# Inverses of a chunked delta rule: by 16x16 blocks on VectorE, the block below them by products on TensorE

**Profile.** One profiled execution on the slowest core, in us unless ns is written; L12 is line 12 of the kernel. 1 busy time (PEld: TensorE's weight loads), 2 busy tenths in 40 slices (PEclk: granted clock), 3 DMA queues, 4 the chain that ended last, 5 costly groups with the idle time before them and its releaser, 6 DMA issues. The chain is left out here.

```text
span 1990.5 us, 44985 instructions
## 1 busy us (share of the span) xinstructions
PE 1158.4 (58%) x15803; PEld 948.9 (48%) x15803; DVE 1302.9 (65%) x3198; ACT 692.4 (35%) x1459; POOL 1001.6 (50%) x1251
## 2 busy tenths in 40 slices
PE   5877720450016877833332335599999246776785
PEld 4555520440015766732332324499999214544454
DVE  5778738779942434538778779745555457777874
ACT  4545420230002222211211210045555126766796
POOL 5475648508700000014343334688887578888741
PEclk7767665795555567656556567799999667888898
DMA  5232489484248263042200030022222211111000
GB/s 164 85 132 91 147 120 223 101 167 110 45 96 191 65 146 83 25 135 77 85 22 0 21 108 9 8 67 71 71 71 68 60 34 29 35 34 33 27 17 22
DMA packets 284964, 153.95 MB, mean 77 GB/s; under 512 B 171776, under 2 KB 250624, under 8 KB 284656
## 3 DMA queue, kind: packets, MB, share of 16 engines
q1 hardware_dynamic: 246512, 119.15, 23.8%
q0 software_dynamic: 8416, 17.25, 3.3%
q10 hardware_dynamic: 29856, 15.18, 3.1%
HBM read 91.16 MB, written 60.36 MB: 76 GB/s over the span
## 5 line engine op out<-in xcount | busy, mean ns | idle before, releaser
L1504 POOL DMA_INDIRECT tl_yk<-scratch_ys,slots x128 | 139.3, 1088 | 43.4 <-issue 40.6
L1345 DVE TENSOR_TENSOR ex_hid<-ex_hp,ex_b 128x512 f32<-128x512 f32 x135 | 93.4, 692 | 97.9 <-PE ex_hp L1395 97.9
L982 POOL MEMSET ao_mhalf<- 128x16 f32 x1 | 0.1, 116 | 295.6 <-POOLq L673 295.6
L1322 POOL DMA_INDIRECT ex_xin<-scratch_c,row_of x135 | 131.7, 976 | 33.2 <-issue 32.5
L1395 PE MATMUL ex_hp<-ex_xT,ex_w1s 128*128 128x128 f32 x1080 | 145.2, 279 | 4.8 <-POOL ex_w1s L1329 4.3
L1404 PE MATMUL ex_yp<-ex_w,ex_hT 128*128 x1080 | 144.5, 278 | 0.6 <-ACT ex_hT L1372 0.6
L1395 PEld LDWEIGHTS ex_hp<-ex_xT,ex_w1s 128*128 128x128 f32 x1080 | 133.8, 195 | 5.3 <-issue 5.3
L1404 PEld LDWEIGHTS ex_yp<-ex_w,ex_hT 128*128 128x128 f32 x1080 | 132.1, 193 | 1.6 <-issue 0.8
L1372 ACT ACTIVATE ex_hT<-ex_hid 128x512 f32<-128x512 f32 x135 | 85.2, 631 | 131.9 <-DVE ex_hid L1345 127.4
L761 PE MATMUL dr_UP<-dr_vb,dr_tT 32*32 32x32 f32 x2048 | 42.7, 230 | 143.9 <-DMA dr_kb<-scratch_kb 136.1
L665 PE MATMUL fi_F<-fi_toep,fi_vst 128*128 128x192 f32 x256 | 51.4, 349 | 126.2 <-DVEq L608 94.8
(11 more groups left out here) (308 smaller groups left out, 3652.6 us busy)
## 6 DMA issues: line engine op xcount, KB each, us to landing
fi_toep<-in_fir_pad SPq DMA_DIRECT2D x32, 384.0 KB, 3.6
scratch_ys<-ex_ys SPq DMA_DIRECT2D x135, 64.0 KB
fi_vwin<-scratch_v SPq DMA_DIRECT2D x16, 512.0 KB, 11.3
scratch_v<-di_vt SPq DMA_DIRECT2D x16, 256.0 KB, 2.2
scratch_vb<-di_vb SPq DMA_DIRECT2D x16, 256.0 KB, 2.1
scratch_k<-di_kt SPq DMA_DIRECT2D x16, 256.0 KB, 2.4
scratch_kb<-di_kb SPq DMA_DIRECT2D x16, 256.0 KB, 2.8
scratch_qT<-di_kq SPq DMA_DIRECT2D x16, 256.0 KB, 3.2
```

The costliest lines, as they stand in the source:

```text
L1322: pool.indirect_dma_start(out=xin[j % DEEP][:, :], out_offset=None, in_=tokens, in_offset=bass.IndirectOffsetOnAxis(ap=res["row_of"][:, j: ...
L1345: dve.tensor_tensor(hid[i % 2][:, :, :], h_ps[i % 2][:, :, :], by_channel, ALU.add).then_inc(hid_ready, 1)
L1504: pool.indirect_dma_start(out=yk[b % 2][:, n, t, :], out_offset=None, in_=scr["ys"], in_offset=bass.IndirectOffsetOnAxis(ap=res["slots"][: ...
```

**Timings so far.**

| what | us |
|---|---|
| median of 3 runs | 1986.33 |
| profiled execution, its own time | 1992.22 |
| profiled execution, its span | 1990.5 |
| FIR and inverses: first transfer of A issued | 277.78 |
| FIR and inverses: first step of VectorE's first solve | 315.25 |
| FIR and inverses: VectorE's four solves, busy in all, products and additions | 80.0 and 67.4 |
| FIR and inverses: last transfer of T issued | 569.22 |
| delta rule: first transfer of T issued | 574.57 |
| delta rule: first product of the preparation | 581.8 |

**Computes.**

```python
def _delta_rule_chunkwise(q, k, v, beta):      # CHUNK = 32, H = 4, DK = DV = 32
    ...
    v = v * beta[..., None]
    kb = k * beta[..., None]
    ...
    A = jnp.where(tri_strict, -(kbc @ jnp.swapaxes(kc, -1, -2)), 0.0)
    M = eye - A
    T = solve_triangular(M, jnp.broadcast_to(eye, M.shape), lower=True)
    u = T @ vc
    w = T @ kbc
    def step(S, inp):
        q_i, k_i, u_i, w_i = inp
        attn = jnp.where(causal, q_i @ jnp.swapaxes(k_i, -1, -2), 0.0)
        u_adj = u_i - w_i @ S
        o_i = q_i @ S + attn @ u_adj
        return (S + jnp.swapaxes(k_i, -1, -2) @ u_adj, o_i)
    ...
local_s = _fir(v_direct, fir_s)      # 3 taps
local_m = _fir(v_direct, fir_m)      # 15
local_l = _fir(v_direct, fir_l)      # 63
```

**Change tried.** The 32x32 inverse is cut into 16x16 blocks. VectorE inverts only the two blocks on the diagonal, for all sequences ahead of the FIR: 15 steps on two sets of 128 partitions with 8 blocks each. GpSimd has no solves any more. T in DRAM holds the two diagonal blocks alone. In the delta rule's preparation of each sequence they are loaded into a cleared tile, turned by a transpose of 32x32 blocks on VectorE, multiplied on TensorE with the block of A that lies below the diagonal, copied out by ScalarE, multiplied again, and added to the diagonal blocks by VectorE; u and w follow. The preparation's buffers become a ring of 3, and its products stand all in one place of the step.

```diff
--- before.py
+++ after.py
@@ fir_and_inverses @@
-        GP = 2
-        SHARE = BATCH // GP // 2
-        first = {"pool": 0, "dve": SHARE}
-        am = {e: [sb(f"am_{e}{m}", [P, CH, CH]) for m in range(2)] for e in ("pool", "dve")}
-        um = {e: [sb(f"um_{e}{m}", [P, CH, CH]) for m in range(2)] for e in ("pool", "dve")}
-        pr = {e: sb(f"pr_{e}", [P, CH * CH // 4 + CH]) for e in ("pool", "dve")}
+        HB = CH // 2
+        QUADS, QG = 2, 4
+        MATS = QG * 2
+        am, um = ([sb(f"{n}{q}", [P, QG, 2, HB, HB]) for q in range(QUADS)] for n in ("am", "um"))
+        pr = [sb(f"pr{q}", [P, MATS * (HB // 2) ** 2]) for q in range(QUADS)]
...
-        def matrices(eng, e, k):
-
-            g = first[e] + k
-            if k >= 2:
-                eng.wait_ge(solved[e], k - 1)
-            for b in range(GP):
-                for c in range(CPT):
-                    src = scr["A"][g * GP + b, c * CH:(c + 1) * CH, :].rearrange("i (x j) -> x i j", j=CH)
-                    p0 = b * 64 + c * 16
-                    eng.dma_start(am[e][k % 2][p0:p0 + 16, :, :], src).then_inc(mats_in[e][k % 2], 16)
+        SOLVED = 2 + 2 * (HB - 1)
+        def matrices(eng, q):
+            for g in range(QG):
+                for b in range(2):
+                    for k in range(2):
+                        src = scr["A"][(q * QG + g) * 2 + b, :, :].rearrange("(c k i) (x j) -> c k x i j", c=CPT, k=2, x=TPS * H)
+                        for c in range(CPT):
+                            p0 = b * 64 + c * 16
+                            eng.dma_start(am[q][p0:p0 + 16, g, k, :, :], src[c, k, :, :, k * HB:(k + 1) * HB]).then_inc(mats_in[q], 16)
...
-            matrices(sp, "dve", 0)
-            matrices(sp, "dve", 1)
+            for q in range(QUADS):
+                matrices(sp, q)
+            sp.wait_ge(prb, 1)
+            sp.dma_start(scr["probs"].rearrange("(t p) g -> p t g", p=P), PR[:, :, :]).then_inc(pw_out, 16)
+            sp.wait_ge(pw_out, 16)
+            sp.dma_start(pw[:, :, :], scr["probs"].rearrange("(w t) g -> w t g", t=WIN)).then_inc(pw_in, 16)
...
-            matrices(sp, "pool", 2)
-            matrices(sp, "dve", 2)
...
-            matrices(sp, "pool", 3)
-            matrices(sp, "dve", 3)
...
-        @block.gpsimd
-        def _(pool):
-            for m in range(2):
-                pool.sem_inc(mats_out["pool"][m], 16)
-            with pool.Fori(0, SHARE // 2) as j:
-                for m in range(2):
-                    chain = Chain(pool, pown, 2 * j + m, SOLVE, waits=pool_waits)
-                    solve(pool, "pool", chain, m, j)
...
-            solve_group(0)
+            every = lambda a: a[:, :, :, :, :].rearrange("p g k a b -> p (g k) a b")
+            for q in range(QUADS):
+                dve.memset(um[q][:, :, :, :, :], 0.0).then_inc(stepped[q], 1)
+            for q in range(QUADS):
+                dve.wait_ge(stepped[q], 1)
+                dve.memset(every(um[q]).rearrange("p m a b -> p m (a b)")[:, :, 0:HB * HB:HB + 1], 1.0).then_inc(stepped[q], 1)
+                dve.wait_ge(mats_in[q], 16 * QG * 2 * 2 * CPT)
+            for j in range(HB - 1):
+                n, m = j + 1, HB - 1 - j
+                prod = lambda q: pr[q][:, 0:MATS * n * m].rearrange("p (g a b) -> p g a b", g=MATS, a=n)
+                for q in range(QUADS):
+                    dve.wait_ge(stepped[q], 2 * j + 2)
+                    dve.tensor_tensor(prod(q), every(um[q])[:, :, 0:n, j:j + 1].to_broadcast([P, MATS, n, m]),
+                                      every(am[q])[:, :, j + 1:, j].unsqueeze(2).to_broadcast([P, MATS, n, m]), ALU.mult).then_inc(stepped[q], 1)
+                for q in range(QUADS):
+                    dve.wait_ge(stepped[q], 2 * j + 3)
+                    dve.tensor_tensor(every(um[q])[:, :, 0:n, j + 1:], every(um[q])[:, :, 0:n, j + 1:], prod(q), ALU.add).then_inc(stepped[q], 1)
...
-            for k in range(1, SHARE):
-                solve_group(k)
...
+            for b in range(BATCH):
+                act_e.dma_start(vwin[:, b, :, :], bass.AP(tensor=scr["v"].tensor, offset=b * (SEQ + WIN) * D,
+                                                          ap=[[D, P], [WIN * D, NWIN], [1, D]])).then_inc(win_in, 16)
+            for q in range(QUADS):
+                act_e.wait_ge(stepped[q], SOLVED)
+                act_e.dma_start(scr["T"][q * QG:(q + 1) * QG].rearrange("g p n -> p g n"),
+                                um[q][:, :, :, :, :].rearrange("p g k a b -> p g (k a b)")).then_inc(mats_out[q], 16)
...
@@ delta_rule @@
-        tT, aT = sets("tT", [P, X2, CH]), sets("aT", [P, X2, CH])
-        kk, kb, vb = (sets(n, [P, TPS, D]) for n in ("kk", "kb", "vb"))
+        HB, RB = CH // 2, 3
+        ring = lambda name, shape: [sb(f"{name}{r}", shape) for r in range(RB)]
+        aT, kk = sets("aT", [P, X2, CH]), sets("kk", [P, TPS, D])
+        yd, xd, low, mid, tT = (ring(n, [P, X2, CH]) for n in ("yd", "xd", "low", "mid", "tT"))
+        kb, vb = ring("kb", [P, TPS, D]), ring("vb", [P, TPS, D])
...
+            def prepare(k):
+                r = k % RB
+                if k >= RB:
+                    sp.wait_ge(w_done, CPT * (k - RB + 1))
+                    sp.wait_ge(u_done, k - RB + 1)
+                for c in range(CPT):
+                    x0 = (k % 2) * 64 + c * 16
+                    blocks = scr["T"][k // 2, x0:x0 + 16, :].rearrange("x (k a b) -> k a x b", k=2, a=HB)
+                    for h in range(2):
+                        h0 = c * CH + h * HB
+                        sp.dma_start(yd[r][h0:h0 + HB, :, h * HB:(h + 1) * HB], blocks[h]).then_inc(prep_in[r], 16)
+                    h0 = c * CH + HB
+                    sp.dma_start(low[r][h0:h0 + HB, :, 0:HB], scr["A"][k, h0:h0 + HB, :].rearrange("i (x j) -> i x j", j=CH)[:, :, 0:HB]).then_inc(prep_in[r], 16)
+                sp.dma_start(flat(vb[r][:, :, :]), scr["vb"][k]).then_inc(prep_in[r], 16)
+                sp.dma_start(flat(kb[r][:, :, :]), scr["kb"][k]).then_inc(prep_in[r], 16)
...
-                for b in range(GB):
-                    if g >= 2:
-
-                        sp.wait_ge(w_done, CPT * (GB * (g - 2) + b + 1))
-                        sp.wait_ge(u_done, GB * (g - 2) + b + 1)
-                    for c in range(CPT):
-                        first = (b % 2) * 64 + c * 16
-                        tsrc = scr["T"][g * (GB // 2) + b // 2, first:first + 16, :]
-                        sp.dma_start(tT[m][b][rows(c), :, :], tsrc.rearrange("x (j i) -> j x i", i=CH)).then_inc(prep_in[m][b], 16)
-                    sp.dma_start(flat(vb[m][b][:, :, :]), seq("vb", b)).then_inc(prep_in[m][b], 16)
-                    sp.dma_start(flat(kb[m][b][:, :, :]), seq("kb", b)).then_inc(prep_in[m][b], 16)
+                if g == 0:
+                    for b in range(GB):
+                        prepare(b)
...
+                if g + 1 < TURNS:
+                    for b in range(GB):
+                        prepare((g + 1) * GB + b)
...
+            def each_block(out, lhsT, rhs):
+                for t in range(TPS):
+                    for h in range(H):
+                        for c in range(CPT):
+                            ins = pe.matmul(out[rows(c), h * TPS + t, :], lhsT[rows(c), h * TPS + t, :], rhs[rows(c), h * TPS + t, :], start=True, stop=True)
+                return ins
+
+            def lower(g, b):
+
+                k = GB * g + b
+                pe.wait_ge(xd_ready, k + 1)
+                if k:
+                    pe.wait_ge(u_ready, k)
+                each_block(blocks(UP), low[k % RB], yd[k % RB]).then_inc(lower_done, 1)
+
+            def upper(g, b):
+
+                k = GB * g + b
+                pe.wait_ge(mid_ready, k + 1)
+                each_block(blocks(UP), xd[k % RB], mid[k % RB]).then_inc(upper_done, 1)
...
+            def prepare(g, b, j):
+                if j == 0:
+                    lower(g, b)
+                elif j == 1:
+                    upper(g, b)
+                elif j == 2:
+                    for t in range(TPS):
+                        u_part(g, b, t)
+                    for c in range(2):
+                        w_part(g, b, c)
+                else:
+                    for c in range(2, CPT):
+                        w_part(g, b, c)
+
             for b in range(GB):
                 for j in range(TPS):
-                    u_part(0, b, j)
-                    w_part(0, b, j)
+                    prepare(0, b, j)
...
-                        u_part(g + 1, n // TPS, n % TPS)
+                        prepare(g + 1, n // TPS, n % TPS)
...
-                    if g + 1 < TURNS:
-                        w_part(g + 1, n // TPS, n % TPS)
...
+            def turned(k):
+
+                dve.wait_ge(prep_in[k % RB], PREP * (k // RB + 1))
+                if k >= RB:
+                    dve.wait_ge(upper_done, k - RB + 1)
+                dve.transpose(flat(xd[k % RB][:, :, :]), flat(yd[k % RB][:, :, :])).then_inc(xd_ready, 1)
+
```

(104 more changed lines are left out.)

**After the run.** The edit cost 2.4% of the run time.

The changed kernel takes 2038.39 us (median of 4 runs, 2037.86 to 2041.18) against 1988.63 us for the kernel before beside it: a ratio of 1.0244, 95% interval 1.0208 to 1.028, so about 49 us slower. The profiled execution took 2037.86 us; its span is 2036.0 us, 45.5 us longer than that of before.

What follows compares the result with a forecast made beforehand. Between the inverses and the delta rule everything was taken to wait for VectorE. The terms -79 + 20 + 27 = -32 us gave 1954 us, 8 in 10 between 1912 and 1988.

Steps and rivals of the forecast that it cites:

- The solves behind the FIR fall away: Between inverses and delta rule: 121 us of solving go, 42 us come in their place, 79 us saved.
- The load of all A before the solving: Stage's start: 128 transfers estimated at 65 us, where the first solve could begin after 38: +25 us.
- The solving: VectorE's 60 chained operations: some 40 us plus clearing, against 37 for the one old solve there: +5 us.
- The bare store of the FIR's output: After the FIR: the 12.2 us store, formerly under the solves, is now exposed: +12 us.
- The first four preparations: Delta rule: doubled products with transpose, copy and addition serially between them take 40 us instead of some 20.
- double the products, now in lumps: Delta rule's turns: preparing cost 7 us each; doubling adds about 9 us in each of three turns: +27.
- The strongest way to the other side: Strided four-dimensional operations twice as slow (+40 us), lumps 20 us a turn (+33 more): about 2027 us; slower overall 0.11.
- the 47 that had been forecast for products and chain together: Delta rule: +20 us for the first four preparations and +27 us for the three turns.

**Why the prediction was wrong.**

The forecast was 1954 us, faster; the kernel took 2038.39 us, slower, outside the range. **The main cause: the change adds 32 blocks of 256 instructions to TensorE in the delta rule, where it already ran at about one block in 4 us.** A block is one packet of 16 KB on the queue that brings TensorE its instructions. While TensorE waits for the next one, the profile shows an idle time that ends with no event of another engine (an "issue" gap): 58 of them, 93.1 us in all, stand in the changed kernel ahead of the loop over the chunks and in its three turns with preparation, and each ends 1.1 to 1.6 us after a packet of this queue has landed. Issuing the preparation's products twice in the kernel before, which adds the same 32 blocks and nothing else of the change, cost 119 us (2113.68 us in one run, against 1994.9) and made the delta rule as long as in the changed kernel (74 us from its first load to that loop and turns of 90, 101 and 96 us, against 75 and 95, 98, 96). Taking 30 of the 32 blocks out of the changed kernel, with the columns, TensorE's running time for them and the chain left in, gave back 83 us: 1962.07 us, 1.7% faster than the kernel before. (That kernel serves 16 matrices with the weights of one, so it leaves out most of the right lower blocks.)

Point by point:

- *The solves behind the FIR fall away, and that part saves 79 us.* It saved 79.1, counted from the stage's first load. Its terms were less good than their sum: two errors of 15 and 14 us cancelled, which was luck. The load of all A before the solving was put at +25 and cost 39.8 us (solving begins 77.3 us into the stage instead of 37.5). The solving was put 5 us longer and was 9 us shorter (33.3 us for all, against 42.6 from the first step of the old first solve to its end, with GpSimd solving beside it). The bare store of the FIR's output was put at 12 us and cost 11.7 (17.1 from its issue to the delta rule's first load, where 5.4 stood behind the last store of T). 39.8 - 9.3 + 11.7 = 42.2, where the sum had 42.
- *The first four preparations take 40 us instead of 20, +20.* To the loop it became +35.6 us. Doubling was right, the 20 us was not: it was read from a stretch of 21 us that held 718 of the 1024 products (as the profile counts them) of these preparations. In whole they took 31.4 us before, 8 blocks, and 62.7 after, 16 blocks: 16 us for each preparation, 4 blocks at 4 us. The other 4.3 us are a later start: the first product came 11.5 us after the first load, not 7.2.
- *"double the products, now in lumps between the state's product and its update, should add about 9 us in each of three turns": this is the step that failed.* It measured +26.9, +30.6 and +33.0, in sum 63 us over the forecast. The price of the first products had been read from the difference between a turn with and one without them, 67 - 60 = 7 us (from turn start to turn start it is 5 to 10). That difference was small because the last turn, 10 blocks in 58 us, was not short of instructions: it has one "issue" gap, and the first 6 or 7 blocks more partly filled its idle time. With 16 or 17 blocks in 63 to 68 us the turn stood already at the pace at which blocks come, and from there each of the 8 further ones costs its full 3.9 us: 31 us a turn. A second helping was priced at the rate of the first, across a limit.
- *The strongest way to the other side was slower solving on VectorE and lumps of 20 us a turn, 2027 us.* The side was right and half of the reason: the solves were faster, not slower; the turns cost 27 to 33 us, and not because of where the products stood but of how many instructions they were: doubled at their old places in the kernel before, they made the turns 22 to 33 us longer.
- The range and the chance of 0.11 for slower held only the costs of engines and transfers. Instructions were not among them, though the trace of before already had TensorE's "issue" gaps, 33 of them, 39.1 us in all, in the three turns with preparation.

What of the cost is the new chain (loads, transpose, copy, addition and the waits between engines) and not the instructions? With its products cut to 4 small matmuls the delta rule still lost 44 us against before: 11 ahead of the loop, 20 in the first turn (13.5 of them the late data of the fifth sequence), 4 and 9 in the other two. That this is near the 47 that had been forecast for products and chain together is chance, and the two costs don't add: the added instructions alone cost 119 us in the kernel before, the chain alone 44, both together 126 in the changed kernel. While TensorE waits for its next block, the chain's waits pass unseen.

TensorE's columns are not the cause: with a quarter of the new products' columns and all the instructions the kernel took 2044.02 us, 1.0254 of before. Nor do the turns follow the granted clock: at 0.57, 0.64 and 0.66 of full speed the changed kernel's three turns took 95.0, 98.3 and 96.0 us.

**What to carry to other kernels.**

Count TensorE's instructions, not only its columns: an fp32 product of 32x32 blocks is four instructions here, and 64 such products cost about 3.9 us once the stage runs at the pace at which blocks arrive, however short each is. Before pricing an addition by the difference between a stretch with and one without the same work, ask whether the stretch with it stands at a limit already; "issue" gaps after every 128 products, and as many packets on the instruction queue as the stretch has four-microsecond pieces, say that it does. The queue's packets confirm it where each gap ends shortly after one has landed. Work moved to TensorE in many small products is cheap only while the stage is below that pace.

**What the runs showed of the hardware that was not expected.**

TensorE took its instructions in blocks of 16 KB, 256 instructions, and in this stage came through one in about 3.9 us, while it ran the same instructions in under 2 us once it had them (105 products and as many weight loads in 1.65 us). The packets of the instruction queue followed the count of TensorE's instructions over seven kernels: 109 before; 111 with 4 matmuls for each new product, of 512 columns or of 32; 125 with 32; 141 in the changed kernel, in the one with a quarter of the columns, and in the kernel before with doubled products. That a gap is the wait for the next block shows in its place, after every 128 products or a multiple of that, and in its end, 1.1 to 1.6 us after a packet has landed. The copying of 16 KB is not what fills the 3.9 us, for a packet took 1.0 us (median) and no two overlapped; after a gap the next one started 1.0 us or more after TensorE had resumed. Why none starts earlier stays open: no run changed the queue. The share of the data transfers is no good candidate: before, the turns of 68, 68 and 63 us had a DMA share of 0.59, 0.49 and 0.29.

The Trainium skill's page "Runtime: NRT & Kernel Launch", section "Instruction fetch mechanics", says that the sequencer refills in 16 KiB blocks of 256 instructions, with which the packets here agree, and that crossing a boundary is mostly hidden. The measurement differs here: 32 more blocks cost 119 us in the kernel before, 3.7 us each.

Between the gaps, the columns of such a small product did not show: 105 products of 8 columns took 1.61 us, 105 of 32 columns 1.65 us, both at a granted clock of 0.50, the lower of its two levels (1.2 GHz).
